# x of a graph attention layer turned by VectorE's 32x32 transpose from a second, quadrant-ordered copy, instead of by TensorE

## The chip, the cores and the metric

One core of one Trainium2 chip. The metric is the device time of one execution in microseconds (us), the median of three runs.

## The reference

x is 128 graphs of 128 nodes with 512 features, all float32; adj is one 128x128 mask for every graph. For each graph, cut to what matters:

```
z_l = x W_lang^T ; z_g = x W_grav^T ; v = x W_V^T
A_l = max(zn zn^T, 0) * not_eye           # zn: rows of z_l over their norms
A_g = exp(-|z_g_i - z_g_j|^2 / (2 sigma^2)) * not_eye
K   = w_l * rownorm(A_l * adj) + (1 - w_l) * rownorm(A_g * adj)
y   = layernorm(x + (K v) W_O^T)
```

## The kernel before, in words

Both Gram matrices are computed as x (W^T W) x^T, with W^T W made once, its upper triangle alone with half a diagonal (`u_hi`, `u_lo`; two of them, index a), and W_V^T W_O^T is folded into one matrix (`wvo_hi`, `wvo_lo`). Every float32 operand of a product is split in two parts, a high part in the PE's replicated-float32 format and the rest (low part), and each product is three matmuls: high by high, high by low, low by high. ScalarE makes the high part with a copy, VectorE the low part with a subtraction.

The work goes in 32 groups of four graphs (g), with two sets of buffers by parity. One `iteration(g)` on TensorE does, in this order: the Gram products of g (48 matmuls with 256 columns), the aggregates K v of the group before (12 matmuls with 512 columns), the value products of g (`value`, 12 matmuls for each of the four graphs) and between them the turns `turn_p`, `turn_q`, `turn_s` (four 128x128 transposes each, through the PSUM tile `turn_ps`), and then the eight projections of group g + 1 (`project`, 60 matmuls in all, chunks in the order 3, 0, 2, 1, twice), with `turn_k` behind the sixth. The results of projections 0 to 7 are t_hi and t_lo; the Gram products start on t up to the seventh (`grams`, a wait for NT * (g + 1) - 1) and need the eighth for their last part.

The projections and the value products take x turned, features on the partitions (`xt_hi`, `xt_lo`). Before, TensorE turns it: `turn_x` (line 263) is four 128x128 transposes of one graph into the PSUM tile `xt_ps`. There is one such tile, so each turn waits until VectorE has made the low part of the graph before (`xt_lo_made`). The four turns for group g + 1 stand in iteration g: one ahead of the Gram products, one behind `turn_p`, one behind `turn_q`, one three quarters through the third value product. ScalarE and VectorE each have a `split_x` behind every one. GpSimd copies x (`copy_x`, line 956) into the output tile `y_nodes`, of which the odd one is the buffer of the W_O matrix, so that VectorE's `residual` (line 788) can add the aggregate there; this copy also frees `x_nodes` for the load of the group after next (line 224). The rest of GpSimd's work in an iteration is a chain of small operations for the row norms (`node_scale`, from line 921), one scaling (`scale_s`, line 945) and the chain of the layernorm (`layernorm_factors`).

The queues are written by hand on every engine, with semaphores between them; each engine takes its instructions in order. The first group is prepared at the start of the program: both weight Grams, the turn of W_O (`turn_wo`, line 377, which waits for parts of `u_lo`), and the first four turns of x between them.

Of the kernel before, what the change touches and what calls it, by code (L numbers as in the profile page):

```python
# [30 lines left out]
F32 = mybir.dt.float32  # L31
# [29 lines left out]

GRAM_ORDER = [e for e, a in PROJECT_ORDER[:C]]
# [4 lines left out]
def attention_layernorm(nc, x, adj, w_lang, w_grav, w_v, w_o, gate_logit, log_sigma, y):  # L67
    with ExitStack() as ctx:
# [16 lines left out]
        x_nodes = [sb(f"x_nodes{i}", [P, GB, D]) for i in range(2)]  # L85
# [59 lines left out]
        xt_ps = psum("xt_ps", [P, C, N])  # L145
# [22 lines left out]
        x_loaded = [[sem(f"x_loaded{i}_{b}") for b in range(GB)] for i in range(2)]  # L168
        y_stored = [sem(f"y_stored{b}") for b in range(GB)]

        xt_made, t_made, v_made, o_made = sem("xt_made"), sem("t_made"), sem("v_made"), sem("o_made")
# [5 lines left out]
        x_copied, resid_made = sem("x_copied"), sem("resid_made")  # L177
# [15 lines left out]
        def x_loads(g, parity):  # L193

            return 16 + (g - parity) * 8
# [7 lines left out]
        def _(sp):  # L203
            for k in range(C):
                sp.dma_start(wl_raw[:, k], w_lang[k * P:(k + 1) * P]).then_inc(wl_loaded[k], 16)
            sp.dma_start(wg_raw[:], by_rows(w_grav)).then_inc(wg_loaded, 16)
            for b in range(GB):
                sp.dma_start(x_nodes[0][:, b], x[b]).then_inc(x_loaded[0][b], 16)
# [5 lines left out]
            for b in range(GB):  # L214
                sp.dma_start(x_nodes[1][:, b], x[GB + b]).then_inc(x_loaded[1][b], 16)

            x_pairs = x.rearrange("(i q b) n d -> i q b n d", q=2, b=GB)
            y_pairs = y.rearrange("(i q b) n d -> i q b n d", q=2, b=GB)

            def load(g, parity, x_after):  # L220

                for b in range(GB):
                    sp.wait_ge(x_copied, GB * g + b + 1)
                    sp.dma_start(x_nodes[parity][:, b], x_after[b]).then_inc(x_loaded[parity][b], 16)
# [6 lines left out]
            load(0, 0, x_pairs[1, 0])  # L231
# [5 lines left out]
            load(NG - 3, 1, x_pairs[NG // 2 - 1, 1])  # L237
            store(NG - 4, 0, y_pairs[NG // 2 - 2, 0])
            store(NG - 3, 1, y_pairs[NG // 2 - 2, 1])
            store(NG - 2, 0, y_pairs[NG // 2 - 1, 0])  # L240
# [11 lines left out]
        def _(pe):  # L252
# [5 lines left out]

            def turn_x(g, parity, b):

                pe.wait_ge(x_loaded[parity][b], x_loads(g, parity))
                for c in range(C):
                    last = nc.tensor.transpose(xt_ps[:, c], x_nodes[parity][:, b, c * P:(c + 1) * P], ident[:])  # L263
                last.then_inc(xt_made, 1)
# [116 lines left out]
            turn_x(0, 0, 0)  # L381
# [615 lines left out]
```

## Time and profile before

| | |
|---|---|
| median of 3 runs | 1243.3 us (1242.9 to 1243.51) |
| time of the profiled execution | 1243.56 us |
| its span | 1241.4 us, mean granted clock 0.994 |
| busy: PE, DVE, ACT, POOL | 98%, 70%, 37%, 26% |
| DMA moved | 71.58 MB, 17.1% of 16 engines' span |

PE is TensorE (matmuls; PEld its weight loads), DVE VectorE, ACT ScalarE, POOL GpSimd, SP the engine that issues the DMAs. A matmul's duration overlaps with the next one's, so the pace is read from the distance of their starts. The page is one execution; its time is the span and 2.2 us around it.

### The profile page before, as it was taken

What the parts mean: (1) busy time and instruction counts of PE and PEld (TensorE: products, weight loads), DVE (VectorE), ACT (ScalarE), POOL (GpSimd) and SP (SyncE); (2) the same over time, 40 slices, a digit from 0 to 9 for tenths busy, and PEclk for the clock granted to TensorE, in tenths of its full rate; (3) what the DMA queues carried; (4) which work ended last, traced back from release to release, by engine and by line L of the source; (5) the groups of instructions that cost most, each with busy time, mean ns of one, the idle gap of its engine ahead of it and who ended that gap; (6) DMA issues with size and microseconds to landing.
All of it is one profiled execution on the core that took longest, in us unless ns stands there. A gap on an engine that the chain in (4) does not pass through costs nothing.

```text
span 1241.4 us, 20777 instructions
## 1 busy us (share of the span) xinstructions
PE 1214.4 (98%) x6576; PEld 1036.4 (83%) x6576; DVE 871.4 (70%) x1945; ACT 460.9 (37%) x770; POOL 319.0 (26%) x953
## 2 busy tenths in 40 slices
PE   9999999999999999999999999999999999999994
PEld 8888888888888888888888888888888888888883
DVE  4567766677766676776677776677776667776667
ACT  4333333334333334333334333334333334333432
POOL 0013223213323212323212323312323312323312
PEclk9999999999999999999999999999999999999997
DMA  5011212011121111121111121112122112122001
GB/s 205 2 34 36 68 68 68 34 68 43 59 68 68 38 64 53 48 68 68 42 59 61 41 68 68 44 57 68 34 68 68 51 50 68 34 68 68 34 34 68
DMA packets 39471, 71.58 MB, mean 58 GB/s; under 512 B 4512, under 2 KB 4640, under 8 KB 39456
## 3 DMA queue, kind: packets, MB, share of 16 engines
q1 hardware_dynamic: 39456, 71.39, 17.1%
q8 instruction: 8, 0.13, 0.0%
q14 instruction: 7, 0.06, 0.0%
HBM read 37.82 MB, written 33.55 MB: 57 GB/s over the span
## 4 chain that ended last, share of the span: by engine, by line
PE 91%; DVE 5%; ACT 2%; issue 2%; ACTq 0%; POOL 0%; DVEq 0%; POOLq 0%
PE ring L256 43%; PE ring L284 8%; PE ring L282 8%; PE ring L283 8%; PE gram_ps L295 5%; PE gram_ps L296 5%; PE gram_ps L297 5%; PE turn_ps L323 5%; PE xt_ps L263 4%; DVE d_g L737 2%; DVE xt_lo L620 2%; ACT xt_hi L496 1%; PE ring L360 1%; PE gram_ps L256 0%; PE turn_ps L352 0%
## 5 line engine op out<-in xcount | busy, mean ns | idle before, releaser
L496 ACT ACTIVATE t_hi<-ring 128x512 fp32r<-128x512 f32 x256 | 153.1, 598 | 280.1 <-PE ring L256 274.8
L256 PE MATMUL ring<-xt_hi,u_hi 128*128 128x512 f32 x640 | 252.3, 394 | 0.0
L256 PE MATMUL ring<-xt_hi,u_lo 128*128 128x512 f32 x640 | 249.8, 390 | 0.0
L256 PE MATMUL ring<-xt_lo,u_hi 128*128 128x512 f32 x640 | 249.1, 389 | 0.0
L620 DVE TENSOR_TENSOR t_lo<-ring,t_hi 128x512 fp32r<-128x512 f32 x256 | 174.9, 685 | 99.8 <-ACT t_hi L496 99.8
L282 PE MATMUL ring<-wvo_hi,xt_hi 128*128 128x512 f32 x512 | 210.5, 411 | 0.0
L284 PE MATMUL ring<-wvo_hi,xt_lo 128*128 128x512 f32 x512 | 200.3, 391 | 0.0
L283 PE MATMUL ring<-wvo_lo,xt_hi 128*128 128x512 f32 x512 | 199.8, 390 | 0.0
L496 ACT ACTIVATE v_hi<-ring 128x512 fp32r<-128x512 f32 x128 | 76.5, 598 | 286.1 <-PE ring L284 283.1
L295 PE MATMUL gram_ps<-t_hi,xt_hi 128*128 128x256 f32 x512 | 147.3, 288 | 0.1
L296 PE MATMUL gram_ps<-t_lo,xt_hi 128*128 128x256 f32 x512 | 144.8, 283 | 0.0
L297 PE MATMUL gram_ps<-t_hi,xt_lo 128*128 128x256 f32 x512 | 144.6, 282 | 0.0
L256 PEld LDWEIGHTS ring<-xt_hi,u_lo 128*128 128x128 f32 x640 | 120.1, 188 | 25.7
L256 PEld LDWEIGHTS ring<-xt_lo,u_hi 128*128 128x128 f32 x640 | 120.3, 188 | 24.2
L256 PEld LDWEIGHTS ring<-xt_hi,u_hi 128*128 128x128 f32 x640 | 120.2, 188 | 24.0
L921 POOL TENSOR_TENSOR root<-root 128x4 f32<-128x4 f32 x96 | 19.0, 198 | 424.9 <-DVE root L723 419.9
L921 POOL TENSOR_TENSOR ln_root<-ln_root 128x4 f32<-128x4 f32 x93 | 18.5, 199 | 426.5 <-DVE ln_root L815 421.6
L708 DVE TENSOR_TENSOR p_diag<-gram_ps,ident 128x512 f32<-128x512 f32 x64 | 44.3, 691 | 114.9 <-PE gram_ps L297 114.9
L284 PEld LDWEIGHTS ring<-wvo_hi,xt_lo 128*128 128x128 f32 x512 | 96.1, 188 | 20.6
L620 DVE TENSOR_TENSOR xt_lo<-xt_ps,xt_hi 128x512 fp32r<-128x512 f32 x128 | 87.8, 686 | 32.0 <-ACT xt_hi L496 29.6
L283 PEld LDWEIGHTS ring<-wvo_lo,xt_hi 128*128 128x128 f32 x512 | 96.7, 189 | 15.7
L282 PEld LDWEIGHTS ring<-wvo_hi,xt_hi 128*128 128x128 f32 x512 | 96.4, 188 | 15.6
(130 smaller groups left out, 2049.4 us busy)
## 6 DMA issues: line engine op xcount, KB each, us to landing
x_nodes<-in_x SPq DMA_DIRECT2D x128, 256.0 KB, 2.9
out_y<-y_nodes SPq DMA_DIRECT2D x64, 256.0 KB, 2.1
out_y<-wo_raw SPq DMA_DIRECT2D x64, 256.0 KB, 2.1
wl_raw<-in_L_gnn_W_lang SPq DMA_DIRECT2D x4, 256.0 KB, 3.6
wg_raw<-in_L_gnn_W_grav SPq DMA_DIRECT2D x1, 1024.0 KB, 7.5
wo_raw<-in_L_gnn_W_O SPq DMA_DIRECT2D x1, 1024.0 KB, 9.8
wv_raw<-in_L_gnn_W_V SPq DMA_DIRECT2D x1, 1024.0 KB, 12.1
adj_sb<-in_adj SPq DMA_DIRECT2D x1, 64.0 KB, 11.3
```

The costliest lines, as they stand in the source:

```text
L256: last = nc.tensor.matmul(out, lhsT, rhs, start=(n == 0), stop=(n == len(pairs) - 1))
L263: last = nc.tensor.transpose(xt_ps[:, c], x_nodes[parity][:, b, c * P:(c + 1) * P], ident[:])
L282: nc.tensor.matmul(ring[b][:], xh, wvo_hi[:, c], start=(c == 0), stop=False)
L283: nc.tensor.matmul(ring[b][:], xh, wvo_lo[:, c], start=False, stop=False)
L284: last = nc.tensor.matmul(ring[b][:], xl, wvo_hi[:, c], start=False, stop=(c == C - 1))
L295: nc.tensor.matmul(out, xh, th, start=(c == GRAM_ORDER[0]), stop=False)
L296: nc.tensor.matmul(out, xh, tl, start=False, stop=False)
L297: last = nc.tensor.matmul(out, xl, th, start=False, stop=(c == GRAM_ORDER[-1]))
L323: last = nc.tensor.transpose(to[:, b], m[:, b], ident[:])
L496: return nc.scalar.activation(out, in_, ACT.Copy)
L620: return nc.vector.tensor_tensor(out, whole, hi.bitcast(F32), ALU.subtract)
L708: nc.vector.tensor_tensor(p_diag[:, graphs].rearrange("p b a n -> p (b a) n"), gram_ps[:, graphs].rearrange("p b a n -> p (b a) n"), ident ...
```

## The change

x is loaded twice. The first copy goes into `x_quads` with the features by quadrant: partition 32 q + t holds feature block q (128 features) of the nodes 32 j + t, in runs of 128 numbers (four DMAs for a group, one for each quadrant q, `load_quads`). VectorE's transpose of 32x32 blocks (`turn_x`, one instruction for each graph) turns this into `x_whole`, in which partition 32 q + t of chunk c is feature 128 q + 32 c + t. Features are so renumbered on the partitions, and the columns of W_lang, W_grav and W_V are written in the same order when they are split (`permuted`, `natural`), which leaves the products as they were. The second copy goes straight into the output tile (`load_nodes`), so GpSimd's copy is gone, and `residual` waits for this load. GpSimd takes over the low part of x. TensorE has no turn of x left, and no `xt_ps`. In the diff below, the first `split_x` is ScalarE's, `turn_x` is VectorE's and the last `split_x` is GpSimd's.

```
+        x_quads = sb("x_quads", [P, GB * Q, P])
+        x_whole = sb("x_whole", [P, C, GB, N])
...
+            return group.rearrange("b (j t) (q f) -> q t (b j) f", t=32, q=Q)
...
+            def load_quads(group):
+                quads = by_quads(group)
+                for q in range(Q):
+                    sp.dma_start(x_quads[q * 32:(q + 1) * 32], quads[q]).then_inc(quads_loaded, 16)
+            def load_nodes(g, parity, group, stored=True):
+                for b in range(GB):
+                    if stored:
+                        sp.wait_ge(y_stored[b], 16 * (g - 1))
+                    sp.dma_start(y_nodes[parity][:, b], group[b]).then_inc(x_loaded[b], 16)
...
             with sp.Fori(0, NG // 2 - 2) as pair:
-                load(2 * pair + 1, 1, x_pairs[pair + 1, 1])
                 store(2 * pair, 0, y_pairs[pair, 0])
-                load(2 * pair + 2, 0, x_pairs[pair + 2, 0])
+                load_nodes(2 * pair + 2, 0, x_pairs[pair + 1, 0])
+                sp.wait_ge(x_turned, GB * (2 * pair + 4))
+                load_quads(x_pairs[pair + 2, 0])
...
             pe.wait_ge(w_lo_made, 2 * C)
             for d in range(C):
                 gram_of_grav(d)
-                if d < C - 1:
-                    pe.wait_ge(xt_lo_made, d + 1)
-                    turn_x(0, 0, d + 1)
...
             def iteration(g, parity, first=False, last=False):
-                if not last:
-                    turn_next(*following, 0)
...
-                if not last:
-                    turn_next(*following, 1)
                 value_after(g, parity, 1, first)
                 turn_q(g)
-                if not last:
-                    turn_next(*following, 2)
-                value_after(g, parity, 2, first, (0, 1, 2))
-                if not last:
-                    turn_next(*following, 3)
-                value(g, parity, 2, (3,))
+                value_after(g, parity, 2, first)
...
             def split_x(g, parity, b):
-                act.wait_ge(xt_made, GB * g + b + 1)
-                hi_of(xt_hi[parity][:, :, b], xt_ps[:]).then_inc(xt_hi_made, 1)
+                act.wait_ge(x_turned, GB * g + b + 1)
+                hi_of(xt_hi[parity][:, :, b], x_whole[:, :, b]).then_inc(xt_hi_made, 1)
...
+            def turn_x(g, parity):
+                dve.wait_ge(quads_loaded, 16 * Q * (g + 1))
+                for b in range(GB):
+                    nc.vector.transpose(x_whole[:, :, b],
+                                        x_quads[:, b * Q:(b + 1) * Q].rearrange("p j (c t) -> p c j t", c=C))\
+                        .then_inc(x_turned, 1)
...
+            def split_x(g, parity):
+                for b in range(GB):
+                    pool.wait_ge(xt_hi_made, GB * g + b + 1)
+                    nc.gpsimd.tensor_tensor(xt_lo[parity][:, :, b], x_whole[:, :, b], xt_hi[parity][:, :, b].bitcast(F32),
+                                            ALU.subtract).then_inc(xt_lo_made, 1)
+            def iteration(g, parity, before=2, last=False):
+                if not last:
+                    split_x(g + 1, 1 - parity)
                 node_scale(g)
                 scale_s(g)
-                copy_x(g, parity, to_stored=before == 2)
```

ScalarE's four `split_x` of a group now stand together at the head of its iteration, and at the start of the program ahead of `split_u(0)`; on VectorE, `turn_x` stands at the same places.

On TensorE, the end of the projections and the start of the Gram products, before (`L256` is a projection's matmul):

```order
L256 MATMUL ring<-xt_hi,u_lo 128x512
L263 MATMUL xt_ps<-ident,x_nodes 128x128 x4
L304 ISA
L295 MATMUL gram_ps<-t_hi,xt_hi 128x256
L296 MATMUL gram_ps<-t_lo,xt_hi 128x256
```

And now (`L283` is the projection, `L315` and `L316` the Gram products):

```order
L283 MATMUL ring<-xt_hi,u_lo 128x512
L489 UNCONDITIONAL_BRANCH
L324 ISA
L315 MATMUL gram_ps<-t_hi,xt_hi 128x256
L316 MATMUL gram_ps<-t_lo,xt_hi 128x256
```

Nothing stands any more between the last projection and the wait for t ahead of the Gram products.

On VectorE, the head of an iteration, before:

```order
L620 TENSOR_TENSOR t_lo<-ring,t_hi 128x4x128
L623 ISA
L620 TENSOR_TENSOR xt_lo<-xt_ps,xt_hi 128x4x128
L708 TENSOR_TENSOR p_diag<-gram_ps,ident 128x512 x2
L788 TENSOR_TENSOR wo_raw<-ring,wo_raw 128x512
```

And now:

```order
L616 TENSOR_TENSOR t_lo<-ring,t_hi 128x4x128
L620 ISA
L622 STREAM_TRANSPOSE x_whole<-x_quads 128x4x128 x4
L704 ISA
L705 TENSOR_TENSOR p_diag<-gram_ps,ident 128x512
L704 REGISTER_ALU
L705 TENSOR_TENSOR p_diag<-gram_ps,ident 128x512
L784 REGISTER_ALU
L785 TENSOR_TENSOR wo_raw<-ring,wo_raw 128x512
```

Four transposes stand where one low part of x stood; the other three low parts of x, which stood further down, are gone from VectorE.

## Rows read from the trace of the kernel before

**Rows 1.** The page: busy times of the engines, and the chain that ended last, by lines.

```profile
PE 1214.4 (98%) x6576; PEld 1036.4 (83%) x6576; DVE 871.4 (70%) x1945; ACT 460.9 (37%) x770; POOL 319.0 (26%) x953
...
PE ring L256 43%; PE ring L284 8%; PE ring L282 8%; PE ring L283 8%; PE gram_ps L295 5%; PE gram_ps L296 5%; PE gram_ps L297 5%; PE turn_ps L323 5%; PE xt_ps L263 4%; DVE d_g L737 2%; DVE xt_lo L620 2%; ACT xt_hi L496 1%; PE ring L360 1%; PE gram_ps L256 0%; PE turn_ps L352 0%
```

**Rows 2.** Groups by line and shape: busy us, mean ns, idle before.

```profile
L620 DVE TENSOR_TENSOR xt_lo<-xt_ps,xt_hi 128x512 fp32r<-128x512 f32 x128 | 87.8, 686 | 32.0 <-ACT xt_hi L496 29.6
...
L263 PE MATMUL xt_ps<-ident,x_nodes 128*128 128x128 f32 x512 | 78.5, 276 | 8.0 <-DVE xt_lo L620 8.0
...
L956 POOL TENSOR_TENSOR y_nodes<-x_nodes,row_scale 128x512 f32<-128x512 f32 x64 | 65.1, 1049 | 0.0
...
L716 DVE TENSOR_REDUCE diag<-p_diag 128x8 f32<-128x1024 f32 x32 | 38.7, 1209 | 0.0
```

**Rows 3.** Waits of the whole span: total us, times, longest.

```profile
POOL root L921 <- DVE root L723: 419.9, 32, 57.0
...
ACT p_l L562 <- DVE p_diag L708: 102.7, 32, 5.9
...
PE xt_ps L263 <- DVE xt_lo L620: 8.0, 31, 0.3
```

**Rows 4.** Timeline, end of the projections into the Gram products: start us, us, what.

```profile
602.74 0.69 DVE L620 TENSOR_TENSOR t_lo<-ring,t_hi 128x512 fp32r<-128x512 f32 x1 [1.24 <-ACT t_hi L496]
...
603.05 0.40 PE L256 MATMUL ring<-xt_hi,u_lo 128*128 128x512 f32 x1
...
603.28 0.60 PE L263 MATMUL xt_ps<-ident,x_nodes 128*128 128x128 f32 x4
...
603.84 0.29 PE L296 MATMUL gram_ps<-t_lo,xt_hi 128*128 128x256 f32 x1
```

**Rows 5.** Timeline, around the fourth turn of an iteration, all engines.

```profile
621.15 0.69 DVE L620 TENSOR_TENSOR xt_lo<-xt_ps,xt_hi 128x512 fp32r<-128x512 f32 x1
621.25 0.39 PE L284 MATMUL ring<-wvo_hi,xt_lo 128*128 128x512 f32 x1
...
621.90 0.66 PE L263 MATMUL xt_ps<-ident,x_nodes 128*128 128x128 f32 x4 [0.26 <-DVE xt_lo L620]
```

**Rows 6.** Timeline, PE, the products behind that turn.

```profile
622.31 0.48 PE L282 MATMUL ring<-wvo_hi,xt_hi 128*128 128x512 f32 x1
622.63 0.39 PE L283 MATMUL ring<-wvo_lo,xt_hi 128*128 128x512 f32 x1
```

**Rows 7.** Timeline, DVE, head of the same iteration.

```profile
604.72 0.68 DVE L620 TENSOR_TENSOR xt_lo<-xt_ps,xt_hi 128x512 fp32r<-128x512 f32 x1
...
609.67 0.69 DVE L708 TENSOR_TENSOR p_diag<-gram_ps,ident 128x512 f32<-128x512 f32 x1 [1.11 <-PE gram_ps L297]
610.36 0.69 DVE L788 TENSOR_TENSOR y_nodes<-ring,y_nodes 128x512 f32<-128x512 f32 x1
```

**Rows 8.** Timeline, PE, the first value product of that iteration.

```profile
612.22 0.39 PE L282 MATMUL ring<-wvo_hi,xt_hi 128*128 128x512 f32 x1
```

**Rows 9.** Timeline, PE, the next iteration's first turn.

```profile
640.38 0.60 PE L263 MATMUL xt_ps<-ident,x_nodes 128*128 128x128 f32 x4
```

**Rows 10.** Timeline, start of the program.

```profile
10.82 2.50 DVE L620 TENSOR_TENSOR t_lo<-wg_raw,t_lo 128x512 fp32r<-128x512 f32 x4 [2.66 <-ACT t_lo L496]
...
14.94 0.49 ACT L496 ACTIVATE u_hi<-ring 128x384 fp32r<-128x384 f32 x1
...
16.15 0.28 DVE L653 SCALAR_TENSOR_TENSOR u_lo<-ring,u_hi 128x128 fp32r<-128x128 f32 x1
```

**Rows 11.** Chain of waits, start of the program: start us, us, what.

```profile
20.14 0.87 PE ring L377 x8
```

**Rows 12.** The page: DMA issues, KB each, median us to landing.

```profile
x_nodes<-in_x SPq DMA_DIRECT2D x128, 256.0 KB, 2.9
out_y<-y_nodes SPq DMA_DIRECT2D x64, 256.0 KB, 2.1
```

**Rows 13.** DMA of 40 us around that iteration: packets, MB, share.

```profile
q1 hardware_dynamic: 1152, 2.10, 16.0%
```

More of the change, by code:

```diff
@@ L60 @@
 NT = len(PROJECT_ORDER)
+Q = P // 32
 GRAM_ORDER = [e for e, a in PROJECT_ORDER[:C]]
@@ L191, in by_rows, with by_quads, permuted, natural @@
             return w.rearrange("(c p) d -> p c d", p=P)
-        def x_loads(g, parity):
-            return 16 + (g - parity) * 8
+        def by_quads(group):
+            return group.rearrange("b (j t) (q f) -> q t (b j) f", t=32, q=Q)
+        def permuted(row):
+            return row.rearrange("p (c q t) -> p q c t", c=C, t=32)
+        def natural(row):
+            return row.rearrange("p (q c t) -> p q c t", q=Q, t=32)
         NS = NEWTON * 4
@@ L206, in _ @@
             sp.dma_start(wg_raw[:], by_rows(w_grav)).then_inc(wg_loaded, 16)
-            for b in range(GB):
-                sp.dma_start(x_nodes[0][:, b], x[b]).then_inc(x_loaded[0][b], 16)
+            load_quads(x_groups[0])
             sp.dma_start(wo_raw[:], by_rows(w_o)).then_inc(wo_loaded, 16)
@@ L213, in _ @@
             sp.dma_start(scalars[:, 1:2], log_sigma.partition_broadcast(P)).then_inc(sigma_loaded, 16)
[L214 to L224, printed above, removed]
[L226 to L231 removed]
+            load_nodes(0, 0, x_groups[0], stored=False)
+            sp.wait_ge(x_turned, GB)
+            load_quads(x_groups[1])
+            sp.wait_ge(wot_made, C)
+            load_nodes(1, 1, x_groups[1], stored=False)
+            sp.wait_ge(x_turned, 2 * GB)
+            load_quads(x_groups[2])
+            sp.wait_ge(x_turned, 3 * GB)
+            load_quads(x_groups[3])
             with sp.Fori(0, NG // 2 - 2) as pair:
[L233 removed]
                 store(2 * pair, 0, y_pairs[pair, 0])
[L235 removed]
+                load_nodes(2 * pair + 2, 0, x_pairs[pair + 1, 0])
+                sp.wait_ge(x_turned, GB * (2 * pair + 4))
+                load_quads(x_pairs[pair + 2, 0])
                 store(2 * pair + 1, 1, y_pairs[pair, 1])
[L237 removed]
+                load_nodes(2 * pair + 3, 1, x_pairs[pair + 1, 1])
+                sp.wait_ge(x_turned, GB * (2 * pair + 5))
+                load_quads(x_pairs[pair + 2, 1])
             store(NG - 4, 0, y_pairs[NG // 2 - 2, 0])
+            load_nodes(NG - 2, 0, x_pairs[NG // 2 - 1, 0])
             store(NG - 3, 1, y_pairs[NG // 2 - 2, 1])
+            load_nodes(NG - 1, 1, x_pairs[NG // 2 - 1, 1])
             store(NG - 2, 0, y_pairs[NG // 2 - 1, 0])
@@ L257, in product @@
                 return last
[L259 to L264, printed above, removed]
             def project(g, parity, t):
@@ L436, in aggregates, with value_after @@
                     aggregate(g, b)
-            def value_after(g, parity, b, first, chunks=range(C)):
+            def value_after(g, parity, b, first):
                 if not first:
                     pe.wait_ge(resid_made, GB * (g - 1) + b + 1)
-                value(g, parity, b, chunks)
-            def turn_next(g, parity, b):
-                pe.wait_ge(xt_lo_made, GB * g + b)
-                turn_x(g, parity, b)
+                value(g, parity, b)
             def iteration(g, parity, first=False, last=False):
                 following = (g + 1, 1 - parity)
-                if not last:
-                    turn_next(*following, 0)
                 if not first:
@@ L579, in iteration @@
                 if not last:
-                    split_x(*following, 0)
+                    for b in range(GB):
+                        split_x(*following, b)
                 if before == 2:
@@ L585, in iteration @@
                 split_v(g, 0)
-                if not last:
-                    split_x(*following, 1)
                 split_v(g, 1)
                 exp_g(g)
-                if not last:
-                    split_x(*following, 2)
-                    split_x(*following, 3)
                 split_v(g, 2)
@@ L620, in lo_of @@
                 return nc.vector.tensor_tensor(out, whole, hi.bitcast(F32), ALU.subtract)
-            def split_x(g, parity, b):
-                dve.wait_ge(xt_hi_made, GB * g + b + 1)
-                lo_of(xt_lo[parity][:, :, b], xt_ps[:], xt_hi[parity][:, :, b]).then_inc(xt_lo_made, 1)
+            def turn_x(g, parity):
+                dve.wait_ge(quads_loaded, 16 * Q * (g + 1))
+                for b in range(GB):
+                    nc.vector.transpose(x_whole[:, :, b],
+                                        x_quads[:, b * Q:(b + 1) * Q].rearrange("p j (c t) -> p c j t", c=C))\
+                        .then_inc(x_turned, 1)
             def split_t(g, t):
@@ L820, in iteration @@
                 if not last:
-                    split_x(*following, 0)
+                    turn_x(*following)
                 mask_diagonal(g, 0)
@@ L833, in iteration @@
                 split_v(g, 0)
-                if not last:
-                    split_x(*following, 1)
                 add_d(g)
@@ L839, in iteration @@
                 split_v(g, 1)
-                if not last:
-                    split_x(*following, 2)
                 edges_g(g)
-                if not last:
-                    split_x(*following, 3)
                 split_v(g, 2)
```

51 lines of the change are left out of this document (20 added, 31 removed).

## The prediction, as put on record before the changed kernel ran

> **What bounds the kernel now.** I read the busy times and the chain that ended last first. TensorE is busy for 98% of the span, VectorE for 70%, GpSimd for 26%, and the chain runs over TensorE's lines, with the turns of x (`xt_ps`, L263) at 4% and VectorE's low part of x at 2% [rows 1]. So the span is TensorE's work plus the few waits it meets, and the question is what it loses and which waits appear. Then the timeline of one iteration, the one that begins at 603.28 us; the next begins at 640.38, so a period is 37.10 us, and TensorE runs in it almost without a gap [rows 4, 9]. The groups by line give the durations, the waits by pair how much room the other engines have [rows 2, 3].
>
> **What the turns of x cost.** The first turn of the iteration starts at 603.28. Without it the first Gram matmul would stand there and the second 0.12 later, at 603.40; in fact the second starts at 603.84 [rows 4]. A turn costs 0.44 us of TensorE's pace (its four matmuls' 0.27 us each overlap). The fourth turn costs more. The matmul ahead of it starts at 621.25, and at a pace of 0.227 the second one behind it would start at 621.70; it starts at 622.63 [rows 5, 6]. Of these 0.93 us 0.44 are the turn and 0.49 a wait: VectorE's low part of the third graph ends at 621.15 + 0.69 = 621.84, and the turn starts 0.06 later [rows 5]. That wait comes 31 times [rows 3], once for each iteration that turns a next group. So the change takes 4 x 0.44 + 0.49 = 2.25 us out of each of 31 iterations: **69.8 us**.
>
> **What it gives back: a wait ahead of the Gram products.** The first turn covered something. The Gram products start when VectorE has the low part of the seventh projection, which ends at 602.74 + 0.69 = 603.43 [rows 4]. With the turn in between this was in time. Now TensorE arrives at 603.28, sees the semaphore at 603.49 (the 0.06 above), and the weight load that would have overlapped no longer does: the wait in rows 5 cost 0.49 where the late start explains 621.90 - 621.48 = 0.42, so 0.07 for that. I take 0.21 + 0.07 = 0.28 us, with 0.15 (the bare difference) and 0.35 as bounds. Iteration 0 does not have it, as its projections are long done: 30 x 0.28 = **8.4 us** (4.5 to 10.5). Late next, behind this one, is the eighth projection's part, needed 18 matmuls of 0.12 later: 2.2 us, against the 1.4 by which it follows the seventh. It stays covered.
>
> **VectorE.** Four low parts of x, 0.69 us each and 0.6 apart, go; four transposes of the same 128x512 come, and all stand at the head. The trace has no transpose. The nearest rows are the one that they replace (0.69 for 512 columns, of which 0.6 remains back to back) and the longest large operation, the reduction of 1024 columns in 1.21 [rows 2]. I take a distance s of 0.6 us, since the number of columns is the same, and keep 1.21 as the upper bound. VectorE can begin at 604.72, where the low part of x begins now. Behind four transposes stand two maskings and the first residual, which now ends at 610.36 + 0.69 and is wanted by the first value product at 612.22 [rows 7, 8], or at 612.05 once TensorE is 0.44 - 0.28 earlier. The residual will be ready at 604.72 + 4s + 2 x 0.6 + 0.69 = 606.6 + 4s. So the transposes cost nothing up to **s = 1.36**; without that cover, each further 0.1 costs 0.4 us in an iteration. At 0.6 the maskings still wait for the Gram products as now. In the middle of the iteration VectorE has three operations fewer, just where TensorE arrives earlier.
>
> **ScalarE** makes four high parts of x at the head where it made one, ahead of the four normalisations and the copy of P (`p_l`). Three more at some 0.5 us are 1.5 us, and it idles 102.7 / 32 = 3.2 us ahead of that copy [rows 3]. No cost.
>
> **GpSimd** loses four copies of 1.05 us and gets four subtractions of the same size [rows 2] at the head. Its next work is the root chain, before which it waits 419.9 / 32 = 13.1 us [rows 3], so 4.2 us fit in. Their result is wanted by the next projections, some 20 us after the head. No cost; even at double length 8.4 us fit in.
>
> **SyncE and the DMAs.** Per group 1 MB more is loaded, in 512-byte runs: 2048 packets. The stretch of 40 us moved 1152 packets at 16% of 16 engines, that is 16 x 40 x 0.16 / 1152 = 0.089 us for a packet of mostly 2 KB [rows 13]. The quadrant load takes 2.8 us if bytes count alone and 11.4 us if each packet costs that much. It stands on SyncE's queue behind four stores and four loads that wait for those stores. With ScalarE's normalisations some 2 us later, the stores at 2.1 and the loads at 2.9 us to landing [rows 12], it is issued some 13 us into the iteration and is needed at its end, 20 us later. Covered at either price. The residual waits for its load half an iteration or more after this has landed.
>
> **The start.** Four turns go: 1.76 us. But ScalarE now makes x's four high parts ahead of U, and all of it waits for the quadrant load. This follows the second weight on the queue, landed at about 10.1 (VectorE's part of it starts at 10.82, one high part later), and VectorE is free at 10.82 + 2.50 = 13.3 [rows 10]. So its transposes start at T = 13.3 by bytes alone or at 21.5 by packets; I take the middle of the prices for a packet, 5.7 us, T = 15.8. U's first low part follows at T + 4 x 0.6 + 0.1 + 0.6 and then 1.5 more (14.94 to 16.15 + 0.28 now [rows 10]), T + 4.6 = 20.4. TensorE wants it at the first turn of W_O, at 20.14 less the three turns of x ahead, 18.8 [rows 11]. It waits 1.6 us, and the second turn some 0.15: a gain of **0** in all, between +1.8 and -5.5. The Trainium skill ("DMA: Bandwidth & Descriptors", Why small descriptors are slow) gives a fixed overhead of about 3 cycles for each packet beside 32-byte beats. By that rule 512 bytes take 19 cycles where a quarter of 2 KB takes 17, an estimate of 13% more time: T stays 13.3, and the sum would be 1.7 us lower. No row here shows 512-byte runs alone.
>
> **Sum.** Against the profiled execution's 1243.56 us: 1243.56 - 69.8 + 8.4 - 0 = 1182.2. It stands 0.26 above the median of 1243.3, so **1181.9 us**. A difference of 0.2% (2.5 us) is about what a measurement of this kernel tells from none.
>
> **The rivals.**
> *The transpose is slow, but covered* (0.15). If one takes 1.21 us, nothing changes in the iterations (606.6 + 4.8 is before 612.05), and the start loses 4 x 0.6: 1184.3. For it: a block must be filled before it can be emptied. The Trainium skill ("VectorE: DVE Perf Modes", The three transpose paths) has 311 ns for 128 columns; four of them are an estimate of 1.24 us, the same case with 0.5 us of cover left. Its microarchitecture page ("Vector Engine (DVE) Microarchitecture Reference", 3.8) says instead one element per cycle and lane, which is the main case.
> *The transposes end the cover* (0.06, slower). Price: with s over 1.36 TensorE waits 4(s - 1.36) at the first value product in each iteration; the gain of 2.25 - 0.28 = 1.97 us is used up at s = 1.36 + 0.49 = 1.85, three times the row's 0.6. At four times, 2.4, it is 4.16 - 1.97 = 2.2 us more per iteration, 31 times: 1311 us. Against it: no large operation here takes over 1.21.
> *GpSimd and VectorE block each other* (0.06). GpSimd's four subtractions now run beside the last transposes and the maskings. If each made VectorE wait its 1.05 us, the residual would be ready at 606.6 + 2.4 + 4.2 = 613.2, 1.15 too late: 1182 + 31 x 1.15 = 1218. Against it: GpSimd's copies ran beside VectorE's work before and neither group's mean differs from its neighbours [rows 2]. The Trainium skill ("SBUF — State Buffer", Who interferes with whom) has this lock between the two only where VectorE reads two tensors from SBUF or runs in a two-port mode; a transpose has one input.
>
> **How the numbers follow.** My forecast has 0.70, the three rivals 0.15, 0.06 and 0.06, and 0.03 is left for what I don't see. The range takes in the bounds of the new wait (-4, +2), of the start (-2, +5.5), the covered slow transpose, and a small stall of up to 0.4 us in each iteration: 1176 to 1199. Faster 0.93, the same 0.01, slower 0.06.
>
> **What would show it.** Right: no L263 group; a period near 35.1 us; a new wait of TensorE on VectorE's t_lo ahead of the Gram products, 30 times, about 0.2 each; transposes 0.6 apart; VectorE still waiting for Gram products ahead of the maskings; GpSimd's subtractions about 1.05. Wrong: a wait of the value product on the residual, a wait of VectorE's transposes on the quadrant load in the steady state, or transposes longer than 1.36.

## The result, and the profile of the changed kernel

The changed kernel takes **1185.76 us** (median of 4 runs, 1185.4 to 1188.14) beside 1243.26 us (1242.9 to 1243.51) of the kernel before: a ratio of 0.9542, 95% interval 0.9525 to 0.9558. The forecast was 1181.9 in 1176 to 1199. The profiled execution of the changed kernel is the longest of the four, 1188.14 us with a span of 1186.3; where it is compared with the profile of before, the difference is that of the spans, 1241.4 - 1186.3 = 55.1 us, somewhat less than the 57.5 between the medians.

First the page: busy times, and the chain that ended last, by lines.

```profile
PE 1160.7 (98%) x6064; PEld 983.9 (83%) x6064; DVE 865.0 (73%) x1945; ACT 466.0 (39%) x770; POOL 354.5 (30%) x953
...
PE ring L283 41%; PE ring L302 10%; PE ring L304 10%; PE ring L303 10%; PE gram_ps L315 6%; PE gram_ps L316 5%; PE gram_ps L317 5%; PE turn_ps L343 5%; DVE t_lo L616 2%; ACT t_hi L498 2%; DMA x_quads<-in_x 1%; PE turn_ps L283 0%; DVE stats L790 0%; DVE wo_raw L785 0%; ACT xt_hi L498 0%
```

Beside [rows 1] TensorE has 512 matmuls fewer and the turns of x are gone from the chain. VectorE's busy time is as before (865 for 871), GpSimd's is 35.5 us longer. The chain is still TensorE's.

The period of an iteration shows where the 55.1 us come from. Taken from the first of the four transposes in `turn_k`, once in each iteration, it is 37.10 us before and 35.27 after: 1.83 us, in each of 30 periods. That is 54.9 us. The first `turn_k` stands at 80.03 before and at 79.83 after. So up to there only 0.20 is won, although iteration 0 has its 2.25 us less: the start loses 2.0.

**The boundary between two iterations.** The timeline of TensorE and VectorE where the projections end and the Gram products begin, as in [rows 4]:

```profile
612.16 0.69 DVE L616 TENSOR_TENSOR t_lo<-ring,t_hi 128x512 fp32r<-128x512 f32 x1 [1.24 <-ACT t_hi L498]
...
612.47 0.39 PE L283 MATMUL ring<-xt_hi,u_lo 128*128 128x512 f32 x1
...
612.97 0.19 PEld L315 LDWEIGHTS gram_ps<-t_hi,xt_hi 128*128 128x128 f32 x1 [0.54 <-issue]
613.00 0.36 PE L315 MATMUL gram_ps<-t_hi,xt_hi 128*128 128x256 f32 x1
...
613.19 0.28 PE L316 MATMUL gram_ps<-t_lo,xt_hi 128*128 128x256 f32 x1
```

The low part ends at 612.16 + 0.69 = 612.85 and the weight load starts 0.12 behind it. At an undisturbed pace the first Gram matmul would stand at 612.47 + 0.23 = 612.70 and the second at 612.82; it stands at 613.19. So the new wait costs **0.37 us**. The profile has it as idle time ahead of a weight load, put down to "issue", and not as a wait for VectorE. The waits of the whole span:

```profile
POOL xt_lo L944 <- ACT xt_hi L498: 202.8, 32, 30.3
...
POOL root L912 <- DVE root L720: 57.5, 32, 11.2
DVE p_diag L705 <- PE gram_ps L317: 57.1, 64, 3.0
...
PEld gram_ps L315 <- issue: 16.6, 31, 0.5
...
ACT xt_hi L498 <- DVE x_whole L622: 47.6, 32, 4.9
...
ACT p_l L562 <- DVE p_diag L705: 8.2, 3, 3.5
...
DVE x_whole L622 <- DMA x_quads<-in_x: 3.2, 1, 3.2
```

The wait of `xt_ps` [rows 3] is gone. The new one comes 31 times, ahead of every iteration but the first; before, it stood only ahead of the last (0.5 us, once), which had no turn to cover it, so it is new 30 times. VectorE still waits for the Gram products ahead of its maskings (`p_diag`), which is its remaining room. GpSimd's wait ahead of the root chain has shrunk from 419.9 us to 57.5, or 1.8 in an iteration, since GpSimd now waits for x's high parts (202.8 us) and makes its subtractions there. ScalarE's wait ahead of the copy of P (`p_l`) has gone from 102.7 us to 8.2; it waits for the transposes instead (47.6 us). Neither made TensorE wait. VectorE waits for a quadrant load once, at the start.

**The head of the iteration.** VectorE, ScalarE and GpSimd behind that boundary:

```profile
613.53 0.69 DVE L616 TENSOR_TENSOR t_lo<-ring,t_hi 128x512 fp32r<-128x512 f32 x1 [0.67 <-ACT t_hi L498]
614.13 2.48 DVE L622 STREAM_TRANSPOSE x_whole<-x_quads 128x512 f32<-128x512 f32 x4
614.87 2.42 ACT L498 ACTIVATE xt_hi<-x_whole 128x512 fp32r<-128x512 f32 x4 [1.38 <-DVE x_whole L622]
615.58 5.08 POOL L944 TENSOR_TENSOR xt_lo<-x_whole,xt_hi 128x512 fp32r<-128x512 f32 x4 [4.56 <-ACT xt_hi L498]
...
617.23 0.69 DVE L705 TENSOR_TENSOR p_diag<-gram_ps,ident 128x512 f32<-128x512 f32 x1 [0.61 <-PE gram_ps L317]
...
619.82 0.69 DVE L785 TENSOR_TENSOR wo_raw<-ring,wo_raw 128x512 f32<-128x512 f32 x1
```

Four transposes take 2.48 us; three distances and one duration of 0.68 make a distance of 0.60, that of the low parts that they replace. The masking behind them waits 0.61 for TensorE, so they delay nothing. The residual ends at 620.51, and the first value product starts at 621.58. GpSimd's four subtractions take 5.08 us, 1.27 apart, where its other work of this size is quicker:

```profile
L944 POOL TENSOR_TENSOR xt_lo<-x_whole,xt_hi 128x512 fp32r<-128x512 f32 x128 | 162.5, 1305 | 202.8 <-ACT xt_hi L498 202.8
...
L936 POOL TENSOR_TENSOR s_scaled<-s_l,row_scale 128x512 f32<-128x512 f32 x32 | 33.4, 1043 | 9.8 <-DVE s_l L730 9.7
```

**The start.** The timeline, beside [rows 10]:

```profile
12.04 2.50 DVE L616 TENSOR_TENSOR t_lo<-wg_raw,t_lo 128x512 fp32r<-128x512 f32 x4 [4.43 <-ACT t_lo L498]
...
14.59 6.71 PE L283 MATMUL gram_ps<-t_lo 128*128 128x512 f32 x24 [1.79 <-DVE t_lo L616]
...
17.73 2.49 DVE L622 STREAM_TRANSPOSE x_whole<-x_quads 128x512 f32<-128x512 f32 x4 [3.20 <-DMA x_quads<-in_x]
...
22.37 1.09 PE L397 MATMUL ring<-ident,wo_raw 128*128 128x128 f32 x8 [1.07 <-DVE u_lo L653]
...
27.04 0.40 PE L283 MATMUL ring<-xt_hi,u_hi 128*128 128x512 f32 x1
```

And the same stretch by windows (busy times of the engines, TensorE's granted clock, the DMA share, GB/s):

```profile
0.00:14.00 14.00, 11.26 (x64) 10.50 (x64) 4.60 (x8) 5.98 (x9) 0.70 (x6) 1.00 0.88 221
14.00:18.00 4.00, 3.41 (x9) 2.72 (x10) 0.80 (x2) 0.00 (x0) 0.00 (x0) 0.62 1.09 256
18.00:22.00 4.00, 3.30 (x17) 2.75 (x15) 2.76 (x6) 3.52 (x10) 2.80 (x3) 0.96 1.06 365
```

The first projection starts at 27.04, in the profile of before at 25.02: 2.02 us later. Three things differ. The second weight's low part comes at 12.04 instead of 10.82 [rows 10], so TensorE idles and the second weight's Gram starts at 14.59. The granted clock, 1.00 in every one of these windows before, is 0.62 from 14 to 18 us; that is a mean between full speed (2.4 GHz) and the lower level (1.2 GHz), and the 24 matmuls take 6.71 us where they take 5.13 in e6 below, at full clock. And the W_O turn waits 1.07 for U's low part. Only the third decides. This is the chain that ended last in that stretch:

```profile
5.33 12.38 DMA x_quads<-in_x
...
17.73 0.72 DVE x_whole L622
...
18.48 2.41 ACT xt_hi L498 x4
...
22.37 1.09 PE ring L397 x8
```

It runs from the last quarter of the quadrant load, issued at 5.33 and landed at 17.71, over the transposes, x's four high parts and U to the W_O turn. The W_O turn starts 2.40 later than before, at 22.37 for 19.97, and 0.38 is won behind it. The late weight and the low clock lie beside this chain: they used up time in which TensorE would otherwise have waited longer ahead of that turn. From the W_O turn to the first projection it is 4.67 us, and 5.05 before, with the fourth turn of x in between, hence the 0.38.

**The DMA queue**, in 35 us of one iteration, beside [rows 13]: packets, MB, share.

```profile
q1 hardware_dynamic: 3264, 3.15, 34.1%
```

That is 16 x 35 x 0.341 = 191 us of engine time. The window of [rows 13] has 16 x 40 x 0.16 = 102 us, so the 2112 packets more (2048 of 512 bytes and 64 small ones) take 89 us, 0.042 each. The two pages have the same for the whole spans, before and after:

```profile
q1 hardware_dynamic: 39456, 71.39, 17.1%
...
q1 hardware_dynamic: 107040, 104.95, 34.0%
```

By them the difference is 6453 - 3396 = 3057 us for 67584 packets, 0.045 each. So **0.042 to 0.045 us for a packet of 512 bytes** is the estimate, with the price of the other kinds taken as unchanged. The page has 6.4 us from issue to landing for a quarter of the quadrant load; the loads of x by full rows now take 3.8 and 3.7 where they took 2.9 [rows 12], and nothing waits for them:

```profile
x_quads<-in_x SPq DMA_DIRECT2D x128, 256.0 KB, 6.4
y_nodes<-in_x SPq DMA_DIRECT2D x64, 256.0 KB, 3.8
```

### The profile page after: what moved, and what is told of

It is laid out like the page before. It is cut to its first block, busy times and chain, and to the rows that moved or that the text cites. A ratio compares the mean times of both kernels' runs of the same rounds, so it can differ in the third digit from the quotient of the medians.

```text
span 1186.3 us, 19692 instructions
## 1 busy us (share of the span) xinstructions
PE 1160.7 (98%) x6064; PEld 983.9 (83%) x6064; DVE 865.0 (73%) x1945; ACT 466.0 (39%) x770; POOL 354.5 (30%) x953
## 4 chain that ended last, share of the span: by engine, by line
PE 92%; DVE 3%; ACT 2%; DMA 1%; issue 1%; SPq 0%; DVEq 0%
PE ring L283 41%; PE ring L302 10%; PE ring L304 10%; PE ring L303 10%; PE gram_ps L315 6%; PE gram_ps L316 5%; PE gram_ps L317 5%; PE turn_ps L343 5%; DVE t_lo L616 2%; ACT t_hi L498 2%; DMA x_quads<-in_x 1%; PE turn_ps L283 0%; DVE stats L790 0%; DVE wo_raw L785 0%; ACT xt_hi L498 0%
## 5 line engine op out<-in xcount | busy, mean ns | idle before, releaser
L283 PE MATMUL ring<-xt_hi,u_hi 128*128 128x512 f32 x640 | 252.3, 394 | 0.0
L283 PE MATMUL ring<-xt_hi,u_lo 128*128 128x512 f32 x640 | 249.6, 390 | 0.0
L283 PE MATMUL ring<-xt_lo,u_hi 128*128 128x512 f32 x640 | 249.1, 389 | 0.0
L944 POOL TENSOR_TENSOR xt_lo<-x_whole,xt_hi 128x512 fp32r<-128x512 f32 x128 | 162.5, 1305 | 202.8 <-ACT xt_hi L498 202.8
L315 PE MATMUL gram_ps<-t_hi,xt_hi 128*128 128x256 f32 x512 | 147.1, 287 | 4.4
L316 PE MATMUL gram_ps<-t_lo,xt_hi 128*128 128x256 f32 x512 | 144.8, 283 | 0.0
L283 PEld LDWEIGHTS ring<-xt_hi,u_lo 128*128 128x128 f32 x640 | 120.1, 188 | 25.7
L283 PEld LDWEIGHTS ring<-xt_lo,u_hi 128*128 128x128 f32 x640 | 120.3, 188 | 24.2
L283 PEld LDWEIGHTS ring<-xt_hi,u_hi 128*128 128x128 f32 x640 | 120.2, 188 | 24.0
L315 PEld LDWEIGHTS gram_ps<-t_hi,xt_hi 128*128 128x128 f32 x512 | 98.0, 191 | 16.6 <-issue 16.6
L616 DVE TENSOR_TENSOR v_lo<-ring,v_hi 128x512 fp32r<-128x512 f32 x128 | 87.6, 684 | 29.7 <-ACT v_hi L498 29.7
```

What stands on the lines that cost most here:

```text
L283: last = nc.tensor.matmul(out, lhsT, rhs, start=(n == 0), stop=(n == len(pairs) - 1))
L315: nc.tensor.matmul(out, xh, th, start=(c == GRAM_ORDER[0]), stop=False)
L316: nc.tensor.matmul(out, xh, tl, start=False, stop=False)
L616: return nc.vector.tensor_tensor(out, whole, hi.bitcast(F32), ALU.subtract)
L944: nc.gpsimd.tensor_tensor(xt_lo[parity][:, :, b], x_whole[:, :, b], xt_hi[parity][:, :, b].bitcast(F32), ALU.subtract).then_inc(xt_lo_made, 1)
```

## The experiments

The kernels are the changed one with one edit each, unless it is said otherwise. Their ratios are to the kernel before, run beside them (medians 1242.78 to 1243.16). "Period" is the distance between the `turn_k` of two iterations.

### What the fourth turn's wait was worth: e8_before_late_turn

The kernel before, with its fourth turn moved behind the whole third value product, where VectorE's low part is long done. Nothing else goes.

```
-                value_after(g, parity, 2, first, (0, 1, 2))
+                value_after(g, parity, 2, first)
                 if not last:
                     turn_next(*following, 3)
-                value(g, parity, 2, (3,))
```

> The kernel before, with its fourth turn of x moved from inside the third value product to behind it, 3 matmuls later. Theory (of what the turns cost, 0.49 us per iteration was a wait for the one PSUM tile, and 0.44 x 4 the turns themselves): the wait is covered, 31 x 0.49 = 15 us less, 1228 us. Rival (the wait turns up again at the next step, or the turns' own cost was larger and the wait smaller): 1240 us or more.

**Measured:** 1227.56 us (1227.11 to 1227.6), ratio 0.9876 (0.986 to 0.9892). The period is 36.59 instead of 37.10, and no wait of `xt_ps` on VectorE is left. The term of 0.49 us for that wait is confirmed as 0.51. It was no property of the turns: one move in the old kernel takes 15.4 us off the 1243.0 measured beside it, where the whole change brings 57.5.

### The new wait ahead of the Gram products: e1_aggregate_first and e2_filler_turn

The aggregates of the group before need neither the Gram products nor the last low parts, so the first of them can stand in the gap.

```
+                    first_aggregate(g - 1)
                 grams(g, parity)
...
-                for b in range(GB):
+                for b in range(1, GB):
                     aggregate(g, b)
```

> The first of the four aggregates of the group before is done ahead of the Gram products instead of behind them (3 matmuls of 0.23 us). Theory (the changed kernel loses 0.37 us in 30 iterations because TensorE arrives at the Gram products before VectorE's low part of the seventh projection): 0.69 us of other work covers it, the period falls from 35.27 to about 34.9 us, and the time from 1185.8 to about 1175. Rival (the 0.37 us are not a wait but the cost of changing over, or the wait turns up again at the first value product, since the maskings start 0.3 us later): period and time stay, 1185 to 1187.

**Measured:** 1174.23 us (1173.62 to 1176.49), ratio 0.9445 (0.9429 to 0.946), and a period of 34.89. TensorE's timeline at the boundary:

```profile
572.03 0.39 PE L283 MATMUL ring<-xt_hi,u_lo 128*128 128x512 f32 x1
572.26 0.39 PE L283 MATMUL ring<-v_hi,kt_hi 128*128 128x512 f32 x1
572.48 0.39 PE L283 MATMUL ring<-v_lo,kt_hi 128*128 128x512 f32 x1
572.71 0.39 PE L283 MATMUL ring<-v_hi,kt_lo 128*128 128x512 f32 x1
572.94 0.28 PE L315 MATMUL gram_ps<-t_hi,xt_hi 128*128 128x256 f32 x1
```

All five keep the pace of 0.23. So the gap was worth 35.27 - 34.89 = 0.38 in each iteration, as read from the timeline. And a kernel without it has a period of 34.89, where the forecast's terms without that wait give 37.10 - 2.25 = 34.85: the turns were worth 2.21.

The second kernel puts dead work back: four transposes of the identity into `turn_ps`, where the first turn of x had stood. Their result is not used.

```
+                    pe.wait_ge(kt_lo_made, g)
+                    for b in range(GB):
+                        nc.tensor.transpose(turn_ps[:, b], ident[:], ident[:])
                 grams(g, parity)
```

> Four transposes of the identity into turn_ps, which nobody reads, stand ahead of the Gram products, where the first turn of x stood. Theory (a turn costs 0.44 us, of which 0.37 only fill the wait that is there without it): +0.07 us in each iteration, period 35.34, 1188 us. Rival (there is no wait to fill, a turn always costs its 0.44): period 35.7, 1199 us.

**Measured:** 1190.28 us (1187.43 to 1190.62), ratio 0.9569 (0.9553 to 0.9585); period 35.30 to 35.31, that is 0.04 more, where work of 0.44 us was added:

```profile
613.82 0.40 PE L283 MATMUL ring<-xt_hi,u_lo 128*128 128x512 f32 x1
614.06 0.60 PE L467 MATMUL turn_ps<-ident 128*128 128x128 f32 x4
614.41 0.36 PE L315 MATMUL gram_ps<-t_hi,xt_hi 128*128 128x256 f32 x1
614.61 0.28 PE L316 MATMUL gram_ps<-t_lo,xt_hi 128*128 128x256 f32 x1
```

So the first of the four turns had cost the old kernel next to nothing: it filled the time in which VectorE finished. The periods explain 1.2 of the 4.5 us between the medians; in this profile the first projection starts at 27.77, 0.7 later than in the changed kernel's.

### How much cover the transposes have: e3_transpose_twice and e4_transpose_thrice

Each of VectorE's transposes in the iterations is made two or three times, the extra ones into weight buffers that are no longer used.

```
+                    for n in range(times):
+                        out = x_whole[:, :, b] if n == times - 1 else (wl_raw, wg_raw)[n][:, :, b * N:(b + 1) * N]
+                        last = nc.vector.transpose(
+                            out, x_quads[:, b * Q:(b + 1) * Q].rearrange("p j (c t) -> p c j t", c=C))
+                    last.then_inc(x_turned, 1)
```

> VectorE does each of the four transposes of an iteration twice, once into a dead weight tile, so a graph's transpose takes s = 1.2 us. Theory (the residual is ready at 616.0 + 4s on the trace's clock and wanted at 621.58, so up to s = 1.39 nothing is lost): period 35.27, 1186 us. Rival (the 0.6 us that VectorE waits ahead of the maskings is all the cover there is, and the rest arrives late at the value products): 1.8 us in each of 31 iterations, 1242 us.

**Measured:** 1188.2 us (1186.69 to 1189.27), ratio 0.9555 (0.9539 to 0.9571), period 35.26. 2.4 us more of VectorE's time in each iteration cost nothing in the period. In this run's profile the start is worse than the changed kernel's: first projection 28.26, with a clock of 0.59 and 0.56 from 14 to 22 us.

> The same three times, s = 1.8 us. Theory: the residual is ready at 616.0 + 7.2 = 623.2, 1.6 us after TensorE wants it, so the period is 36.9 and the time 1186 + 31 x 1.6 = 1236 us, with the wait of the first value product on the residual in the trace. Rival (VectorE's whole work counts, other waits behind it are late too): over 1250 us. Rival (there is more cover): under 1200 us.

**Measured:** 1243.32 us (10 runs, 1241.22 to 1247.46), ratio 1.0 (0.9991 to 1.001), period 37.04: 1.77 more. VectorE's and TensorE's timelines of one iteration (the last of twelve transposes, the maskings, the residual; the value product):

```profile
653.52 0.68 DVE L624 STREAM_TRANSPOSE x_whole<-x_quads 128x512 f32<-128x512 f32 x1
654.11 1.25 DVE L707 TENSOR_TENSOR p_diag<-gram_ps,ident 128x512 f32<-128x512 f32 x2
655.28 0.68 DVE L787 TENSOR_TENSOR wo_raw<-ring,wo_raw 128x512 f32<-128x512 f32 x1
...
656.02 0.50 PE L302 MATMUL ring<-wvo_hi,xt_hi 128*128 128x512 f32 x1 [1.45 <-DVE wo_raw L787]
656.35 0.40 PE L303 MATMUL ring<-wvo_lo,xt_hi 128*128 128x512 f32 x1
```

This is the second rival of the forecast made real: the maskings wait for nothing any more, the value product waits for the residual in each iteration. Three times 0.6 is s = 1.8; the forecast's threshold of 1.36 gives 4 x 0.44 = 1.76. The time is the old kernel's, near that rival's break-even of 1.85. The expectation on record had 1.6 us for each iteration; the 0.17 more come to 5.3 us in 31 iterations, of the 7 above its 1236. The rest lies ahead of the second iteration, as far as one trace shows it. In the profiled execution, the longest of the ten, the first projection starts at 29.65, and from there to its `turn_k` iteration 0 takes 3.7 us more than in the changed kernel: its turn of P waits 1.9 for ScalarE's copy of P, and behind this wait the granted clock is 0.60 from 66 to 70 us.

### GpSimd's subtraction: e9_pool_broadcast

The transposed x as first operand stays; the second becomes one number per partition. The kernel thus leaves out the low part of x.

```
-                    nc.gpsimd.tensor_tensor(xt_lo[parity][:, :, b], x_whole[:, :, b], xt_hi[parity][:, :, b].bitcast(F32),
+                    nc.gpsimd.tensor_tensor(xt_lo[parity][:, :, b], x_whole[:, :, b],
+                                            ident[:, 0:1].unsqueeze(1).broadcast_to([P, C, N]),
```

> GpSimd's subtraction of the high part from x reads, as its second operand, one number per partition of the identity, broadcast over the tile, in place of the tile of high parts; the low part of x is thus left out (a constant is subtracted), all else as in the changed kernel. Theory, the second full tensor costs the time: one takes about 1.05 us as the scaling with a broadcast operand does (1043 ns), four start within 4.2 us and end by it, against 5.02 to 5.08 us in the changed kernel. Rival, something else about the new place (the transposed tile as input, VectorE beside it): the four keep 5.0 us or more and the mean stays near 1305 ns. The whole time stays within 0.3% of the changed kernel (about 1186) by both, since VectorE and TensorE do not wait for the low part at its end.

**Measured:** 1189.41 us in a single execution, a little above the 0.3% expected (the first `turn_k` stands at 81.40, the period is 35.25). The group:

```profile
L944 POOL TENSOR_TENSOR xt_lo<-x_whole,ident 128x512 fp32r<-128x512 f32 x128 | 129.1, 1041 | 206.4 <-ACT xt_hi L498 206.4
```

1041 ns instead of 1305, four in 4.04 us instead of 5.08, with VectorE's work beside it unchanged. So the second full tensor makes it longer by a quarter, not contention with VectorE. The forecast had taken the price from groups whose second operand is broadcast.

### The start: e5_quads_after_weight and e6_u_before_x

In the first, the quadrant load is issued only when the second weight has landed.

```
             sp.dma_start(wg_raw[:], by_rows(w_grav)).then_inc(wg_loaded, 16)
+            sp.wait_ge(wg_loaded, 16)
             load_quads(x_groups[0])
```

> SyncE waits for the second weight to land before it issues the first quadrant load. In the changed kernel the weight landed 1.2 to 3 us later than before, TensorE idled behind it and its granted clock then was lower for some 4 us. Theory (the 2048 small packets of x, issued right behind the weight, take its bandwidth): the weight lands at about 10 us, TensorE has no gap there and no low clock, the first projection starts at about 25.3 instead of 27.0 us, the time is about 1184 us and its runs lie closer together. Rival (the load of x only starts later and pays in full what the weight gains): no change, 1186 us.

**Measured:** 1187.21 us (1186.42 to 1190.69), ratio 0.9561 (0.9545 to 0.9577): no gain. The timeline did what was expected of it:

```profile
9.83 2.50 DVE L617 TENSOR_TENSOR t_lo<-wg_raw,t_lo 128x512 fp32r<-128x512 f32 x4 [2.31 <-ACT t_lo L499]
...
20.64 1.09 PE L398 MATMUL ring<-ident,wo_raw 128*128 128x128 f32 x8 [1.81 <-DVE u_lo L654]
...
25.32 0.40 PE L284 MATMUL ring<-xt_hi,u_hi 128*128 128x512 f32 x1
```

The weight's low part comes 2.2 us sooner than in the changed kernel, TensorE has no gap ahead of the second Gram, and the clock is 1.00 in all windows up to 30 us. The transposes start at 16.01, 1.72 sooner, and the first projection at 25.32, also 1.72 sooner: it moves with the quadrant load's landing, as the chain above says. This profiled execution is the shortest of the kernel's four. But the order of the two loads is not shown to be the cause. In the eight profiles with the changed kernel's order the weight's low part starts anywhere from 10.13 (e10) to 13.76 (e3); in the two with the new order it is 9.83 here and 11.16 in e7; in the two of the old kind 10.82 and 11.39 (e8). The ranges overlap. The median shows no gain, and the runs lie 4.3 us apart, not closer together as expected.

In the second, VectorE and ScalarE split U ahead of the first tile of x.

```
-            turn_x(0, 0)
             split_u(0)
+            turn_x(0, 0)
```

> At the start of the program ScalarE and VectorE split the first U ahead of x instead of behind it. Theory (the turn of W_O waits for U's low part, which stands behind x's load, transposes and high parts): that wait of 1.1 us goes, the first projection starts at about 26 us, 1184.7 us. Rival (the first projection then waits for GpSimd's low parts of x just as long): no change, 1186 us.

**Measured:** 1185.08 us (1183.67 to 1189.32), ratio 0.9544 (0.9523 to 0.9565), not to be told from the changed kernel. In the profiled execution (1184.25) the W_O turn waits for nothing and the first projection starts at 23.15, 3.9 us ahead of the changed kernel's 27.04; the clock is 1.00 up to 30 us, and the weight landed earlier (VectorE's low part of it at 11.02). The 3.9 us are also the difference between the two profiled executions, 1188.14 and 1184.25. So in this profile U ahead of x takes the quadrant load off the chain; the medians differ by 0.7.

### Combined: e7_all_three and e10_aggregate_first_u_first

The first has the edits of e1, e5 and e6, the second those of e1 and e6. (In the second's expectation the first edit is described wrongly: it is the aggregate ahead of the Gram products, as in e1.)

> The first aggregate ahead of the Gram products, U ahead of x, and the quadrant load behind the second weight, together. Theory (the three act at different places, so their gains add; the first projection is then bound by GpSimd's low parts of x at about 24.2 us): 1174.2 - 2.8 = 1171.4 us. Rival (the two at the start share one gain): about 1172.5 us.

> Two edits on top of the changed kernel: VectorE's low parts of the projections' result first (as in the run with the aggregate's low parts first), and at the start the split of the second weight's product ahead of the transposes of the first tile (as in the run with u before x). By the theory the periods are those of the first edit (34.89 us) and the first projection stands at 23.2 to 24.5 us in place of 27: 1 to 2 us less than the first edit alone (1174.2), so 1172.5. Rival: the start's gain is lost again, as it did not show in the timed runs of the second edit alone: 1174.

**Measured:** e7 1173.84 us (1173.24 to 1174.24), ratio 0.9443 (0.9427 to 0.9459); e10 1174.04 (1171.69 to 1177.87), ratio 0.9455 (0.944 to 0.947). The periods are 34.89 and 34.88. The forecasts of 1171.4 and 1172.5 were missed, and so was e7's rival of 1172.5; e10's rival, that the start's gain does not show in the timed runs, came true at 1174. Neither gain over e1 is shown. In e7 the W_O turn waits 1.00 us for W_O's load, now late behind the others, and the first projection starts at 24.52; in e10 it starts at 22.39 in the profiled execution, which is the shortest, 1171.69, yet the other four reach to 1177.87. With e1, e7 and e10 together, the best version is the changed kernel with the first aggregate moved: about 1174 us, 1% below the changed kernel and 5.5% below the one before.

## Why the prediction was right, and where it was off

1. **The turns and their wait, 2.25 us an iteration.** Right. With the new wait removed (e1) the period falls by 2.21; e8 shows the wait's part alone, 0.51 for 0.49.
2. **The wait ahead of the Gram products, 0.28 us.** The mechanism is right, in its place and new 30 times, but mis-sized: 0.37, beyond the bound of 0.35. TensorE arrives 0.15 ahead of the low part's end, as computed (612.70 and 612.85), and the first two Gram matmuls stand 0.19 apart instead of 0.12, as computed too. But behind the end of the low part come 0.12 to the weight load and 0.03 more to the matmul, 0.15 together, where the turn in [rows 5] started 0.06 behind it. Over 30 iterations this is 30 x 0.09 = 2.7 us. The term that was mis-sized is this delay. Its cause is open: the weight load of the turn in [rows 5] waited too, and started with its matmul:

```profile
621.90 0.42 PEld L263 LDWEIGHTS xt_ps<-ident,x_nodes 128*128 128x128 f32 x4 [0.68 <-DVE xt_lo L620]
```

   The changed kernel's trace has both sizes: at the start the second weight's Gram follows VectorE by 0.05 (14.54 to 14.59), the W_O turn by 0.15 (22.22 to 22.37).
3. **VectorE.** Right: the distance is 0.60, the threshold of 1.36 is confirmed from both sides (s = 1.2 free; s = 1.8 costs 1.77 where 1.76 follows). The slow transpose did not come: by the figure that the Trainium skill ("VectorE: DVE Perf Modes", The three transpose paths) gives for 128 columns it would have been an estimate of 1.24; 0.60 was measured. The trace agrees with the other page's one element per cycle and lane ("Vector Engine (DVE) Microarchitecture Reference", 3.8 of the Trainium skill) in so far as 512 columns take a transpose and a subtraction the same 0.60.
4. **ScalarE and GpSimd, no cost.** Right for the time, but with less room than was worked out. GpSimd's subtraction was mis-sized, 1.27 us apart for 1.05, which e9 lays on the second full operand. The forecast set the four against 13.1 us of waiting, and double their length as harmless too; the trace leaves 57.5 / 32 = 1.8 us ahead of the root chain, because GpSimd first waits 6.3 us for x's high parts. What a longer subtraction would cost was not tried. ScalarE's 3.2 us ahead of the copy of P were to shrink by 1.5, and are nearly gone: three more high parts, 0.6 apart, and the wait of 1.4 for the first transpose fill them. The block between GpSimd and VectorE did not come: the transposes beside it keep 0.68 each, and the maskings 0.69.
5. **The DMAs.** Covered, as forecast. The price of a 512-byte packet, at most 0.045 us, lies between the bounds of the forecast (2.8 and 11.4 us for a quadrant load: 2048 x 0.045 / 16 = 5.8, where 5.7 was taken). By the rule of the Trainium skill ("DMA: Bandwidth & Descriptors", Why small descriptors are slow) it would be 0.025, an estimate from 0.089 for 2 KB; the trace has 1.7 to 1.8 times that.
6. **The start, 0.** This is the term that failed: it lost 2.0 us in the profiled execution. The path was right, from the quadrant load over transposes, high parts and U to the W_O turn; what failed is the landing T, taken as 15.8 and measured as 17.7 (inside the bounds of 13.3 to 21.5). With T = 17.7 the forecast's own steps give U's low part at 22.3 (22.2 measured), a wait of 3.5 + 0.15 less the turns' 1.76, so a loss of 1.9. The price for the load was close (5.7 us taken, 5.8 by the price above), but it was set behind a weight landing at 10.1, which landed at 11.3 (8.7 us from issue, 7.5 before); the other 0.7 stay open. The fall of the clock, which the forecast did not have, cost nothing in this execution: the 24 matmuls ended at 21.30, before U's low part was there.

The sum with what was measured: 1243.56 - 69.8 + 30 x 0.37 + 2.0 = 1186.9, and 0.04 an iteration that the turns were less worth, 1.2: 1188.1, where the profiled execution took 1188.14. So the 5.9 us between the forecast's sum of 1182.2 and this execution are the new wait's 2.7, the turns' 1.2 and the start's 2.0. The median is 2.4 us shorter than this execution; what the start is worth in the other three, which have no trace, is open.

Open too is the scatter. The runs of the changed kernel and of most kernels made from it lie 2.6 to 6.2 us apart (e7's 1.0), those of the old one, in any one comparison, within 1.5. In the changed kernel, e5, e6 and e10 the longest run has the lowest mean clock (0.990 or 0.991, for up to 0.994). In the profiles the clock fell at the start, between 14 and 30 us, in the six of the changed kernel's kind in which TensorE had idled 1.8 to 3.7 us in one stretch ahead of the second Gram or of the W_O turn, and did not in e6, e7 and e10, where no such stretch is over 1.0 us. An idle stretch is not enough by itself: in e5 one of 1.81 was followed by no fall, and in e4 one of 2.96 ahead of the second Gram was followed by 5.12 us of matmuls at full clock, the fall coming only behind a second one of 2.45 ahead of the W_O turn. Where the clock falls decides what it costs: in e2 and e4 it fell behind the W_O turn, and from there to the first projection it took 6.2 us instead of 4.7. That the same explains the timed runs was not shown: e6's and e10's start is the best of all, and their runs still scatter.

## What to carry to other kernels

A piece of work that is taken off the bounding engine is worth its pace plus the waits it caused, less the waits it covered: look at what arrives just as it ends, and have another independent piece ready for its place (here one aggregate, 0.38 us an iteration). Where a part of the expected gain is a wait, try that part alone in the old kernel: here over a quarter of the gain (e8, 15.4 of 57.5 us) needed no other engine. And count the room of the engine that takes the work up to the first operation that the bounding engine waits for, as a duration per operation: it says beforehand at which price the gain ends (e3, e4).

## What was not expected of the hardware

- The granted clock of TensorE was 0.62 from 14 to 18 us of the changed kernel, behind an idle stretch of 1.79 us. The 24 matmuls from 14.59 us on took 6.71 us; at full clock (e2, e4 and e6) they take 5.12 to 5.13. In e4 they did so behind an idle stretch of 2.96 us.
- The same 1 MB load of the second weight, issued at 2.60 us in every profile, lets VectorE's low part start between 9.83 and 13.76 us. With 512-byte packets issued behind it the eight starts are 10.13 to 13.76; the small packets may delay it, but the scatter is as large as the effect.
- GpSimd's 128x512 operation takes 1041 ns with a broadcast second operand and 1305 with two full tensors.
